# Cross attention: the next sequence's first two items scored ahead of a sequence's last projection

**Profiler page.** The page is one execution under the profiler, slowest core; times in us unless marked ns, Lnnn a source line. Parts: engine busy times, 40 slices in busy tenths (PEclk is TensorE's granted clock), DMA queues, the critical chain, the costliest instruction groups (busy, mean ns, idle before and its releaser), DMA issues. The chain is left out here.

```text
span 3754.6 us, 54174 instructions
## 1 busy us (share of the span) xinstructions
PE 3437.1 (92%) x18464; PEld 2596.1 (69%) x18464; DVE 1694.3 (45%) x3634; ACT 1271.9 (34%) x3140; POOL 895.3 (24%) x785
## 2 busy tenths in 40 slices
PE   7898896999999959999999979999999599999998
PEld 5666665666666647777777756666666477777776
DVE  4555554555555544333333245555555443333332
ACT  4445453444445421111111144444454111111111
POOL 2111115444444433000000044444444330000000
PEclk9999997999999979999999989999999799999999
DMA  2111102000000031000000020000000321111110
GB/s 78 62 46 43 64 32 89 23 24 23 24 24 24 12 107 59 25 27 22 25 28 25 15 78 24 24 24 21 24 26 12 104 59 29 27 23 22 27 28 12
DMA packets 105994, 137.42 MB, mean 37 GB/s; under 512 B 21994, under 2 KB 50650, under 8 KB 105708
## 3 DMA queue, kind: packets, MB, share of 16 engines
q1 hardware_dynamic: 101100, 125.29, 10.2%
q0 software_dynamic: 4608, 8.39, 1.5%
HBM read 83.33 MB, written 50.33 MB: 36 GB/s over the span
## 5 line engine op out<-in xcount | busy, mean ns | idle before, releaser
L19 PE MATMUL up_mlp<-hT_hi_mlp,w_hi_mlp 128*128 128x512 f32 (+1 forms) x1408 | 562.0, 399 | 15.1 <-DVE hT_lo_mlp L1401 11.3
L20 PE MATMUL up_mlp<-hT_lo_mlp,w_hi_mlp 128*128 128x512 f32 (+1 forms) x1408 | 559.5, 397 | 0.0
L21 PE MATMUL up_mlp<-hT_hi_mlp,w_lo_mlp 128*128 128x512 f32 (+1 forms) x1408 | 558.9, 397 | 0.0
L1409 DVE SCALAR_TENSOR_TENSOR u_mlp<-up_mlp,b_col_mlp,gelu_mlp 128x512 f32<-128x512 f32 (+1 forms) x176 | 132.2, 751 | 881.0 <-ACT gelu_mlp L1352 881.0
L1352 ACT ACTIVATE gelu_mlp<-up_mlp,b_col_mlp 128x512 f32<-128x512 f32 (+1 forms) x176 | 120.9, 687 | 1024.0 <-PE up_mlp L21 1023.9
L1033 DVE CUSTOM_DVE_ANT_0 score_att<-s_bank_att,mask_att,rnorm_att 128x384 f32<-128x384 f32 (+2 forms) x512 | 247.6, 514 | 300.5 <-PE s_bank_att L875 269.7
L963 ACT ACTIVATE prob_att<-score_att,low_att 128x384 f32<-128x384 f32 (+2 forms) x512 | 273.6, 535 | 318.6 <-DVE low_att L1033 267.9
L19 PE MATMUL gen_att<-w_hi_att,hT_hi_att 128*128 128x512 f32 x768 | 326.9, 426 | 28.5 <-ACT qT_att L946 17.7
L791 POOL TENSOR_TENSOR rot_cos_att<-raw_att,tab_att 128x512 f32<-128x512 f32 x128 | 170.4, 1331 | 715.8 <-ACT raw_att L941 715.8
L19 PEld LDWEIGHTS up_mlp<-hT_hi_mlp,w_hi_mlp 128*128 128x128 f32 (+1 forms) x1408 | 261.5, 186 | 91.7 <-DVE hT_lo_mlp L1401 15.0
L20 PE MATMUL gen_att<-w_lo_att,hT_hi_att 128*128 128x512 f32 x768 | 311.0, 405 | 0.0
(11 more groups left out here) (154 smaller groups left out, 6032.8 us busy)
## 6 DMA issues: line engine op xcount, KB each, us to landing
z_att<-z SPq DMA_DIRECT2D x16, 1024.0 KB, 5.6
y<-z_att SPq DMA_DIRECT2D x64, 256.0 KB, 2.0
y_mlp<-y SPq DMA_DIRECT2D x16, 1024.0 KB
w_raw_mlp<-in_L_ffn_w_dram SPq DMA_DIRECT2D x60, 256.0 KB, 3.7
x_cross<-in_x_dram SPq DMA_DIRECT2D x8, 1024.0 KB, 6.1
out_dram<-x_cross SPq DMA_DIRECT2D x32, 256.0 KB, 2.1
z<-z_cross SPq DMA_DIRECT2D x32, 256.0 KB, 2.1
z<-y_mlp SPq DMA_DIRECT2D x32, 256.0 KB, 2.2
```

The source lines that it names most:

```text
L19: pe.matmul(out, lhs_hi, rhs_hi, start=first, stop=False)
L20: pe.matmul(out, lhs_hi, rhs_lo, start=False, stop=False)
L21: return pe.matmul(out, lhs_lo, rhs_hi, start=False, stop=last)
L1409: dve.scalar_tensor_tensor(out=u[0:r, :], in0=bank[pair_of(p, place(c, last))][0:r, :], scalar=b1_col[0:r, 0, c:c + 1], in1=gelu[0:r, :], ...
```

**Starting point.**

| what | value |
|---|---|
| median of three runs | 3759.42 us (3753.97 to 3759.57) |
| the profiled execution's own time | 3756.38 us |
| its span | 3754.6 us |
| PE busy | 3437.1 us (92%) |
| DVE busy | 1694.3 us (45%) |
| ACT busy | 1271.9 us (34%) |
| mean granted TensorE clock | 0.963 |

**Reference program.**

```python
x = x + xattn(_layernorm(x), ctx_1024, mask, W_Q, b_Q, W_K, b_K, W_V, b_V, W_O, b_O)
x = x + ffn(_layernorm(x), ...)          # two layers, not touched
# xattn:
q = q_input @ W_Q + b_Q
k = kv_input @ W_K + b_K
v = kv_input @ W_V + b_V
sim = jnp.einsum('bhqd,bhkd->bhqk', q, k) / jnp.sqrt(jnp.float32(D_H))
sim = jnp.where(mask, neg_inf, sim)
attn = jax.nn.softmax(sim, axis=-1)
out = jnp.einsum('bhqk,bhkd->bhqd', attn, v)
return out @ W_O + b_O
```

**Patch.** The first two items of a sequence leave its steps 0 and 1 on TensorE and DVE; TensorE issues their scores, and DVE their maxima, at step 26 of the sequence before (for the first sequence ahead of the loop). ACT's program keeps its steps. The table `ORDER` and the steps of the small operations are placed anew; among others the last projection `o3` goes from step 27 to 29, behind the scored pair, and the statistics of `o2` come earlier.

```diff
-    ORDER = [(1, "C0'"), (1, "C1'"), (3, "K0'"), (5, "V0'"), (9, "Th0'"), (10, "Th1'"),
-             (10, "Ti0"), (12, "Th2'"), (13, "Th3'"), (14, "Ti1"), (15, "q0'"), (17, "o0"), (18, "Ti2"),
-             (19, "q1'"), (20, "q2'"), (21, "o1"), (22, "Ti3"), (24, "q3'"), (25, "o2"), (27, "o3")]
+    ORDER = [(1, "C0'"), (1, "C1'"), (3, "K0'"), (5, "V0'"), (9, "Th0'"), (9, "Ti0"), (10, "Th1'"),
+             (10, "Th2'"), (12, "Ti1"), (13, "Th3'"), (14, "o0"), (16, "q0'"), (17, "Ti2"), (19, "q1'"),
+             (19, "Ti3"), (20, "q2'"), (23, "o1"), (23, "o2"), (25, "q3'"), (29, "o3")]
...
-    STATS_STEP, NORMALISE_STEP = 4, 8
-    INVERT_STEP, SCALE_STEP = {6: 0, 10: 1, 14: 2, 18: 3}, {11: 0, 15: 1, 19: 2, 23: 3}
-    SPLIT_STEP, RESULT_STEP = {12: 0, 16: 1, 20: 2, 24: 3}, {19: 0, 23: 1, 27: 2, 29: 3}
+    FIRST_PAIR_STEP = 26
+    STATS_STEP = 4
+    NORMALISE_STEP = 7
+    INVERT_STEP = {6: 0, 10: 1, 14: 2, 18: 3}
+    SCALE_STEP = {10: 0, 15: 1, 19: 2, 23: 3}
+    SPLIT_STEP = {12: 0, 17: 1, 20: 2, 22: 3}
+    RESULT_STEP = {19: 0, 23: 1, 25: 2, 29: 3}
...
             def step(n, p, after):      # TensorE
-                pe.wait_ge(neg_done, n + 1)
                 for t in range(LAST_STEP + 1):
-                    if t < ITEMS:
+                    if 2 <= t < ITEMS:
                         scores(n, p, t)
+                    if t == FIRST_PAIR_STEP and after:
+                        pe.wait_ge(neg_done, n + 2)
+                        scores(n + 1, 1 - p, 0)
+                        scores(n + 1, 1 - p, 1)
...
+            pe.wait_ge(neg_done, 1)
+            scores(0, 0, 0)
+            scores(0, 0, 1)
             over_sequences(pe, NS, step)
...
             def step(n, p, after):      # DVE
                 for t in range(LAST_STEP + 1):
-                    if t < ITEMS:
+                    if 2 <= t < ITEMS:
                         minus_tops(n, t)
+                    if t == FIRST_PAIR_STEP and after:
+                        minus_tops(n + 1, 0)
+                        minus_tops(n + 1, 1)
...
+            minus_tops(0, 0)
+            minus_tops(0, 1)
             over_sequences(dve, NS, step)
```

**Effect.** New time over old: 0.9876, so faster.

The changed kernel took 3711.23 us (median of four runs, 3705.68 to 3711.83) beside 3756.69 us before (3753.92 to 3759.57): a ratio of 0.9876 with a 95% interval of 0.9858 to 0.9893, 45 us less. The profiled execution took 3705.68 us with a span of 3703.8 us, 50.8 us under the span before.

The account below looks back on a forecast made before the run. TensorE was taken to set the pace of the cross-attention loop, its one large hole at sequence ends. Gains of 3 x 6 + 4 x 4 = 34 us, new places at nothing, gave 3726 us, range 3711 to 3745 us.

Parts of the forecast that it names:

- The newly placed groups I price at nothing: Cross-attention loop: the new placement of groups changes the time by nothing, within a few us either way.
- Three of seven crossings have the jump: Sequence ends in cross attention: DVE's 2.98 us are the loop's jump back, at three of seven crossings; TensorE waits 6.58 us there.
- the wait at the others: The four crossings without the loop's jump back: TensorE waits about 3.6 us at each, and this wait goes.
- Their maxima and exponentials run under it: Sequence end: the two score pairs go ahead of the last projection, so their maxima and exponentials run during that projection.
- DVE's turn as the last one to arrive: Crossing with a loop jump: item 4's score needs item 2's maxima, behind z on DVE, 8.3 us after the projection.
- The gain of a crossing: Sequence ends in cross attention: about 6 us gained at each of three with a loop jump, 4 us at four without.
- the clock at 0.5 us: Crossing without a loop jump: perhaps 0.5 us of clock gained, besides the wait of about 3.6 us.
- The slower outcome: Moved projections meet unready transposed inverses or delay maxima, 6 us per sequence beyond the crossing's gain: about 3773 us; chance 0.04.

**Why the prediction was right in direction and too small.**

The main cause of the 45 us is the one that was forecast: with the next pair scored ahead of the last projection (called the rotation here), DVE's statistics and z no longer hold up TensorE at the crossing from one sequence to the next. With this alone in the old table, and z of the third projection o2 written ahead of the last projection's statistics, the kernel took 3727.35 us for 3757.09 us, and its cross-attention stage was 30.7 us shorter in the trace. The forecast was 34 us in all, 3726 us, against a measured 3711.23 us at the very edge of the range.

**"The newly placed groups I price at nothing" is the step that failed.** The prediction took the new table of groups and small steps as worth nothing, within a few us. The new tables without the rotation took 3736.88 us for 3755.32 us (ratio 0.9959), and their stage was 18.0 us shorter. In the whole change they do two things. They shorten the middle of each sequence, from its V projection to the end of its last one, by about 1.75 us: 51.2 to 49.5 us without the rotation, 52.5 to 50.8 us with it, and from the rotation with early z to the full change the stage gains 14.5 us. And they move z of o2 ahead of the last projection's statistics, which lets the load of the sequence after next go out 4.1 instead of 6.8 us after that projection. This second thing is worth 8.0 to 11.8 us of the stage together with the rotation: without it the rotation gave only 17 us of whole time, as its short crossing ran into the late load. It was not tried without the rotation, but there DVE never waited for x at these statistics. The prediction did not look at that load; its 34 us for the rotation alone would have been twice too many. Which of the moved groups shortens the middle was not tried; TensorE's waits there fell from about 2.0 to 1.0 us a sequence, the rest is shorter busy time.

**"Three of seven crossings have the jump" was wrong: two have it.** Leaving the loop costs no 3 us. With the loop written out TensorE's waits at those two fell from 6.83 and 6.58 to 3.78 us, so it was right that the 3 us are the loop's turn, and right to put the wait at the others at 3.6 us (3.7).

**"Their maxima and exponentials run under it" held for the maxima alone.** The prediction let the first pair's exponentials run while TensorE works on the last projection. ACT's program waits for that projection, although it reads nothing of it: at a crossing without a turn the exponentials start 0.22 us after its end. At the two turns they start 3.15 and 2.79 us after it, since the turn adds 2.9 and 2.6 us on ACT. The long wait before had hidden that, and TensorE still waits 3.0 and 2.7 us for it. With this, item 4 was scored 11.3 and 10.6 us after the projection at the two turns, where the forecast, which had DVE's turn as the last one to arrive, said 8.3 us. What the kernel would take if ACT did not wait for the projection, or with the loop written out, was not tried.

**The gain of a crossing was wrong in both sorts, and the errors cancelled.** That was luck. For the six crossings that can be measured, from the end of the last projection to the next V projection, the forecast sizes give 3 x 6 + 3 x 4 = 30 us, and 29.8 us came, net of the moved scores. At the two turns it was 2.9 and 3.9 us, not 6, for the reason just given. At the four others it was 4.0, 5.0, 5.2 and 8.7 us, not 4: of that the prediction had put the clock at 0.5 us. With TensorE kept at work through the same wait by matmuls whose results nobody reads, three crossings fell by 1.2 to 6.0 us, 3.2 us in the mean, at a granted clock of 1.00 instead of 0.64 to 0.88, means over stretches partly at 1.2 and partly at 2.4 GHz. So the lower level followed the wait and not the work. The Trainium skill says as much in "TensorE: Matmul & The Clock Gate", Part 1 (The HAM clock gate): an idle TensorE falls to 1.2 GHz and sustained work brings it back to 2.4 GHz. The trace agrees.

**The slower outcome did not come.** It was feared that the moved projections would meet unready inverses: the trace after shows 0.5 us of waiting for them in the whole stage.

**What is not sure.** The stage's 45.2 us compare one execution each. About 2 us of them, the earlier first V group, are that execution's: the kernel before with the loop written out and with the wait filled, whose code ahead of it is that of the kernel before, started it at 59.5 and 59.8 us, not 61.3. Low-clock crossings of 19 us come and go: one in the kernel before, and one, at another place, in that kernel with the loop written out.

**What to carry to other kernels.**

The wait at the end of each sequence cost its own length and then the clock after it; read the granted clock of the stretch behind the wait beside the wait. When a rotation shortens a stretch, look for what had been hidden under it: the next load, the store it waits for, and the small step that the store stands behind in its queue; here one entry in a table decided over a third of the rotation's gain. When work is moved ahead on one engine, see what the next engine's program waits for before it may use the result; here ACT waited for a projection that it does not read. And price a new placement of groups by running it alone: that it does the same work does not make it free of effect.

**What the hardware showed that was not expected.**

The same code became slower when other code ahead of it grew. With 14 matmuls more in cross attention, or with that loop written out, the first MLP, untouched, took 804.9 and 800.4 us instead of 794.9 (one execution each), with two new waits of TensorE without a releaser (4.9 and 4.3 us in all) in the two stretches where shorter ones had stood. That took back 10.0 of a gain of 12.5 us in the one case, and was a part of what cancelled 6.9 us in the other; the whole times, medians of ten runs, were 3755.10 and 3760.90 us beside 3755.32. The Trainium skill, "Runtime: NRT & Kernel Launch", section Instruction fetch mechanics, says that a taken branch to code outside the resident pages must fetch it first. Such a fetch would fit waits that move when code grows, and the 3 us that a loop's turn adds on DVE and on ACT. The traces mark some DMA packets as instructions, and they point the same way. The view of DMA over the longest new wait (1568.7 to 1571.4 us, with the 14 matmuls) has this line, a packet of 16 KB (queue and kind, packets, MB, share):

```profile
q8 instruction: 1, 0.02, 2.2%
```

During each of the three other new waits one such packet moves too, in stages of 800 to 805 us that have 32 of them. In cross attention of the kernel before, packets marked so move in TensorE's waits at the two turns (three and two), and none in its waits at the five other crossings. That a fetch is what ends these waits, no run here shows.
